# Counting node degrees in the attention sums instead of the first experts, with a ring of four PSUM banks

**Profiler page.** How to read it: one execution, slowest core, us unless ns; L and a number is a source line. 1 busy time by engine, 2 the same in 40 slices (tenths; PEclk the granted TensorE clock), 3 DMA queues, 4 the chain that set the end, 5 groups by cost and what they waited for, 6 DMA issues and landing times. The chain is left out here.

```text
span 6228.8 us, 96525 instructions
## 1 busy us (share of the span) xinstructions
PE 4335.6 (70%) x21956; PEld 3581.3 (57%) x21957; DVE 2990.9 (48%) x7116; ACT 2164.7 (35%) x4754; POOL 2952.3 (47%) x3173
## 2 busy tenths in 40 slices
PE   4666662877998677666776666776677767677578
PEld 3444441766887566555665555665566656566555
DVE  3444437664223455454554544555445554445644
ACT  1111112751222344443444334443344434444311
POOL 2444441962332555535555355553555535555233
PEclk8777775987999888888888888888888887888779
DMA  4445452853665344434443344443444434344332
GB/s 151 150 151 163 144 160 75 231 149 118 181 184 163 113 121 121 114 93 117 120 121 107 94 117 116 121 115 95 112 115 120 120 96 116 110 116 121 98 104 94
DMA packets 429274, 782.78 MB, mean 126 GB/s; under 512 B 212508, under 2 KB 269456, under 8 KB 411943
## 3 DMA queue, kind: packets, MB, share of 16 engines
q0 software_dynamic: 136704, 360.53, 21.2%
q1 hardware_dynamic: 282535, 404.21, 21.1%
q10 hardware_dynamic: 9984, 17.47, 0.9%
HBM read 669.16 MB, written 114.48 MB: 126 GB/s over the span
## 5 line engine op out<-in xcount | busy, mean ns | idle before, releaser
L1928 POOL DMA_INDIRECT g_g<-xl_table,g_idx x2080 | 1977.1, 951 | 1577.3 <-issue 1084.0
L1972 PE MATMUL g_b<-g_onehot,g_msg 128*128 128x128 f32 x8320 | 1374.7, 318 | 904.7 <-DVE agg L2060 358.1
L1972 PEld LDWEIGHTS g_b<-g_onehot,g_msg 128*128 128x128 f32 x8320 | 1291.2, 228 | 1129.9 <-DVE agg L2060 835.0
L2060 DVE TENSOR_TENSOR agg<-agg,g_b 128x256 f32 x2080 | 868.1, 417 | 1320.9 <-remote 774.0
L1959 PE MATMUL g_b<-g_we,g_ea 128*128 128x256 f32 x4160 | 1300.0, 443 | 179.0 <-DVE g_msg L2047 120.4
L2031 ACT ACTIVATE g_msg<-g_msg 128x512 f32<-128x512 f32 x1040 | 651.1, 626 | 1145.8 <-DVE g_msg L2047 1090.1
L1959 PEld LDWEIGHTS g_b<-g_we,g_ea 128*128 128x128 f32 x4160 | 849.3, 227 | 298.1 <-DVE g_msg L2047 147.5
L2047 DVE TENSOR_TENSOR g_msg<-g_g,g_b 128x512 f32<-128x512 f32 x1040 | 710.9, 684 | 500.9 <-DMA ex_b<-in_f_b 250.9
L533 PE MATMUL sc_pe_h<-ae_h_rows,sc_onehot 128*128 x1664 | 510.2, 458 | 304.9 <-DVE sc_prod L638 272.2
L501 POOL DMA_INDIRECT sc_g<-h_table,sc_idx x416 | 401.5, 965 | 470.9 <-DVE sc_alpha L630 349.3
L533 PEld LDWEIGHTS sc_pe_h<-ae_h_rows,sc_onehot 128*128 128x128 f32 x1664 | 349.7, 221 | 419.2 <-issue 359.1
(11 more groups left out here) (307 smaller groups left out, 3684.4 us busy)
## 6 DMA issues: line engine op xcount, KB each, us to landing
g_ea<-in_ea SPq DMA_DIRECT2D x260, 512.0 KB
ex_w<-in_f_w SPq DMA_DIRECT2D x80, 1024.0 KB
e_rows<-sc_g SPq DMA_DIRECT2D x52, 1088.0 KB
at_g<-e_rows SPq DMA_DIRECT2D x104, 544.0 KB, 4.5
g_g<-xl_table,g_idx POOLq DMA_INDIRECT x2080
xl_table<-g_rows SPq DMA_DIRECT2D x25, 640.0 KB, 4.0
sc_rel<-rel_row ACTq DMA_DIRECT2D x52, 256.0 KB
sc_g<-h_table,sc_idx POOLq DMA_INDIRECT x416
```

Source lines behind the costliest of these rows:

```text
L1928: nc.gpsimd.indirect_dma_start(out=g.g[:, j, :], out_offset=None, in_=k.xl_table[:, :], in_offset=bass.IndirectOffsetOnAxis(ap=g.idx[:, q, ...
L1972: last = nc.tensor.matmul(ps[u % (SB // 2)][:, at:at + P], g.msg[:, j, b * P:(b + 1) * P], g.onehot[:, j, :], start=True, stop=True)
L2060: nc.vector.tensor_tensor(window, window, ps[u % (SB // 2)][:, i * D:(i + 1) * D] .rearrange("p (b n) -> p b n", b=K), ALU.add).then_inc(g ...
```

**Timings so far.**

| what | us |
|---|---|
| median of 3 runs | 6238.01 (6228.51 to 6242.86) |
| profiled execution, its own time | 6230.56 |
| its span in the trace | 6228.8 |
| TensorE busy, whole span | 4335.6 (70%) |
| VectorE busy | 2990.9 (48%) |
| ScalarE busy | 2164.7 (35%) |
| GpSimd busy | 2952.3 (47%) |
| products of the attention sums (L858), first and last start | 1084.4 and 1356.7 |
| counting matmuls (L1460), first and last start | 1502.6 and 1976.4 |

**Computes.**

```python
# first graph network: attention, summed at each edge's destination
attn = ex / jnp.maximum(denom[dst], 1e-10)
out = jax.ops.segment_sum(h_src * attn[..., None], dst, num_segments=n)
...
# first mixture: two experts of eight for each node
h = jax.nn.relu(jnp.einsum('bsd,hd->bsh', x, W1[e]) + b1[e])
y = jnp.einsum('bsh,dh->bsd', h, W2[e]) + b2[e]
...
# second graph network: how many edges leave each node
deg = jnp.zeros((n,), input_feature.dtype).at[row].add(1.0) + 1.0
dinv = deg ** (-0.5)
```

**Change tried.** The one-hots of the sources and the counting matmuls leave the first experts and go into the attention sums, four edge tiles at a time: VectorE makes them after every fourth addition, one set ahead, and TensorE counts them after the first pair of each four tiles. The sources come from `src_all`, which is already in SBUF, instead of a load of their own. The counting needs a PSUM bank, and the sums' ring goes from eight banks to four. The last round of TensorE and VectorE is written out behind the loop.

```diff
-    ROUNDS = 2
+    ROUNDS, RING = 2, 4
...
-        ps = [bank(f"ps{u}") for u in range(PAIRS)]
+        hi, lo = sb("hi", [P, ET], I32), sb("lo", [P, ET], I32)
+        tile_hot, place_hot = sb("tile_hot", [P, 2, 4, NT], BF16), sb("place_hot", [P, 2, 4, P], BF16)
+        ps = [bank(f"ps{u}") for u in range(RING)]
+        ps_deg = bank("ps_deg")
...
         @block.tensor
...
+            def count(n, r, final):
+
+                pe.wait_ge(hot_src, n * 2 + 2)
+                for j in range(4):
+                    last = nc.tensor.matmul(ps_deg[0:NT, 0:P], tile_hot[:, r, j, :], place_hot[:, r, j, :],
+                                            start=False, stop=final and j == 3)
+                last.then_inc(counted, 1)
...
-                            last = nc.tensor.matmul(ps[u][:, at:at + P], msg[:, j, b * P:(b + 1) * P],
+                            last = nc.tensor.matmul(ps[u % RING][:, at:at + P], msg[:, j, b * P:(b + 1) * P],
                                                     onehot[:, j, :], start=True, stop=True)
                     last.then_inc(summed, 2)
+                    if u % 2 == 0:
+                        count(it * QUADS + v, v % 2, final and v == QUADS - 1)
...
         @block.vector
...
-            dve.sem_inc(added, BODY)
+            dve.sem_inc(added, 2 * RING)
+            dve.wait_ge(halved, 2)
+
+            def hot_sources(n, r):
+
+                dve.wait_ge(counted, n)
+                cols = bass.ds(n * 4, 4)
+                for of, to, width in ((hi, tile_hot, NT), (lo, place_hot, P)):
+                    shape = [P, 4, width]
+                    v.tensor_tensor(to[:, r, :, :], k.iota_row[:, 0:width].unsqueeze(1).broadcast_to(shape),
+                                    of[:, cols].unsqueeze(2).broadcast_to(shape), ALU.is_equal).then_inc(hot_src, 1)
...
                 for j in range(BODY):
                     if j >= LAG or not first:
                         add_tile(it * BODY + j - LAG, (j - LAG) % BODY, bases[j])
...
+                    if j % 4 == 3 and j < BODY - 1:
+                        hot_sources(it * QUADS + j // 4 + 1, (j // 4 + 1) % 2)
+                    if j == BODY - 1 and not final:
+                        hot_sources((it + 1) * QUADS, 0)
...
+            dve.wait_ge(counted, ET // 4 + 1)
+            v.tensor_scalar(k.deg[:], ps_deg[0:NT, 0:P], 1.0, None, ALU.add).then_inc(deg_out, 1)
...
 def experts(k, ffn):
...
-    DEG = ET // ffn.groups
...
-                for j in range(DEG):
-                    last = nc.tensor.matmul(ps_deg[0:NT, 0:P], tile_hot[:, s, j, :], place_hot[:, s, j, :],
-                                            start=False, stop=final and s == 1 and j == DEG - 1)
...
-                    if L == 0:
-                        count(g, s, final)
...
-                if L == 0 and not (final and s):
-                    hot_sources(g + 1, 1 - s)
```

More of the change, by code:

```diff
@@ L844, in attention_sums @@
         away = sb("away", [P, 2, 4, P])
-        ps = [bank(f"ps{u}") for u in range(PAIRS)]
+        hi, lo = sb("hi", [P, ET], I32), sb("lo", [P, ET], I32)
+        tile_hot, place_hot = sb("tile_hot", [P, 2, 4, NT], BF16), sb("place_hot", [P, 2, 4, P], BF16)
+        ps = [bank(f"ps{u}") for u in range(RING)]
+        ps_deg = bank("ps_deg")
         rows_in = [sem(f"rows_in{v}") for v in range(QUADS)]
         attn_in = [sem(f"attn_in{n}") for n in range(2 * ROUNDS)]
-        weighted, unit, distance, hot, summed, added = map(sem, (
-            "weighted", "unit", "distance", "hot", "summed", "added"))
+        weighted, unit, distance, hot, summed, added, halved, blank, hot_src, counted, deg_out = map(sem, (
+            "weighted", "unit", "distance", "hot", "summed", "added", "halved", "blank", "hot_src", "counted", "deg_out"))
         block = c.enter_context(nc.Block())
@@ L926, in _, with body @@
         def _(pe):
+            def count(n, r, final):
[4 more added lines that the diff above has]
+                last.then_inc(counted, 1)
             pe.sem_inc(summed, BODY)
-            with pe.Fori(0, ITERS) as it:
+            pe.wait_ge(blank, 2)
+            nc.tensor.matmul(ps_deg[0:NT, 0:P], tile_hot[:, 1, 0, :], place_hot[:, 1, 0, :], start=True, stop=False
+                             ).then_inc(counted, 1)
+            def body(it, final):
                 for u in range(PAIRS):
@@ L938, in _ @@
                             at = j % 2 * D + b * P
-                            last = nc.tensor.matmul(ps[u][:, at:at + P], msg[:, j, b * P:(b + 1) * P],
+                            last = nc.tensor.matmul(ps[u % RING][:, at:at + P], msg[:, j, b * P:(b + 1) * P],
                                                     onehot[:, j, :], start=True, stop=True)
                     last.then_inc(summed, 2)
+                    if u % 2 == 0:
+                        count(it * QUADS + v, v % 2, final and v == QUADS - 1)
+            with pe.Fori(0, ITERS - 1) as it:
+                body(it, False)
+            body(ITERS - 1, True)
         @block.vector
@@ L947, in _ @@
             nc.vector.memset(one[:], 1.0).then_inc(unit, 1)
-            dve.sem_inc(added, BODY)
+            v = nc.vector
+            v.tensor_scalar(hi[:], k.src_all[:, 0:ET], 7, None, ALU.arith_shift_right).then_inc(halved, 1)
+            v.tensor_scalar(lo[:], k.src_all[:, 0:ET], P - 1, None, ALU.bitwise_and).then_inc(halved, 1)
+            v.memset(tile_hot[:, 1, 0, :], 0.0).then_inc(blank, 1)
+            v.memset(place_hot[:, 1, 0, :], 0.0).then_inc(blank, 1)
+            dve.sem_inc(added, 2 * RING)
[7 more added lines that the diff above has]
+                                    of[:, cols].unsqueeze(2).broadcast_to(shape), ALU.is_equal).then_inc(hot_src, 1)
             def add_tile(n, j, base):
@@ L953, in add_tile, with body @@
                 dve.wait_ge(summed, n - j % 2 + 2 + BODY)
-                dve.wait_ge(added, n + BODY)
-                nc.vector.tensor_tensor(window, window, ps[j // 2][:, j % 2 * D:(j % 2 + 1) * D]
+                dve.wait_ge(added, n + 2 * RING)
+                nc.vector.tensor_tensor(window, window, ps[j // 2 % RING][:, j % 2 * D:(j % 2 + 1) * D]
                                         .rearrange("p (b n) -> p b n", b=K), ALU.add).then_inc(added, 1)
-            def body(it, first):
+            def body(it, first, final):
                 bases = lagging_bases(k, dve, base_regs, it * BODY)
@@ L962, in body @@
                         add_tile(it * BODY + j - LAG, (j - LAG) % BODY, bases[j])
-            body(0, True)
-            with dve.Fori(1, ITERS) as it:
-                body(it, False)
+                    if j % 4 == 3 and j < BODY - 1:
+                        hot_sources(it * QUADS + j // 4 + 1, (j // 4 + 1) % 2)
+                    if j == BODY - 1 and not final:
+                        hot_sources((it + 1) * QUADS, 0)
+            hot_sources(0, 0)
+            dve.wait_ge(counted, 1)
+            body(0, True, False)
+            with dve.Fori(1, ITERS - 1) as it:
+                body(it, False, False)
+            body(ITERS - 1, False, True)
             for i, base in enumerate(lagging_bases(k, dve, base_regs[0:LAG], ET)):
                 add_tile(ET - LAG + i, BODY - LAG + i, base)
-            dve.wait_ge(added, ET + BODY)
+            dve.wait_ge(counted, ET // 4 + 1)
+            v.tensor_scalar(k.deg[:], ps_deg[0:NT, 0:P], 1.0, None, ALU.add).then_inc(deg_out, 1)
+            dve.wait_ge(deg_out, 1)
+            dve.wait_ge(added, ET + 2 * RING)
 class Experts:
@@ L1430, in load @@
                 sp.dma_start(b2[:, s, :], of_b2).then_inc(w_in[s], 16)
-            if L == 0:
-                sp.dma_start(src[:], a["src_cols"]).then_inc(src_in, 16)
             for s in range(2):
@@ L1454, in turn @@
                     last.then_inc(turned, 1)
-            def count(g, s, final):
-                pe.wait_ge(hot_src, g * 2 + 2)
-                for j in range(DEG):
-                    last = nc.tensor.matmul(ps_deg[0:NT, 0:P], tile_hot[:, s, j, :], place_hot[:, s, j, :],
-                                            start=False, stop=final and s == 1 and j == DEG - 1)
-                last.then_inc(counted, 1)
             def pair(it, final):
@@ L1489, in _ @@
             on_tensor(pe, yp[1])
[L1490 to L1493, removed]
             turn(0, 0, 0)
@@ L1529, in _ @@
             v.memset(xb[:], 0.0).then_inc(ready, 1)
[L1530 to L1533, removed]
+            if L == 1:
                 v.memset(xr[:], 0.0).then_inc(ready, 1)
@@ L1547, in ask_x @@
                 v.tensor_copy(of_x[:, s, :], k.slot_node[:, bass.ds(g * B, B)]).then_inc(asked_x, 1)
[L1549 to L1556, removed]
             def replace(n, t):
@@ L1619, in _ @@
                 group(PAIRS - 1, s, False, True)
[L1620 to L1623, removed]
         @block.gpsimd
```

**Estimate beforehand.** The prediction took VectorE to bound the attention sums and TensorE the experts: 6238 + 65 for one-hots in the sums - 27 for counting leaving the experts = 6276 us, given as 6275, range 6246 to 6305.

**Effect.** Change in run time: +1.3%.

The changed kernel took 6314.47 us (median of 10 runs, 6287.27 to 6332.76) where the kernel before, timed beside it, took 6232.8: a ratio of 1.0128, 95% interval 1.0105 to 1.0151, or 80 us more. The profiled execution took 6278.09 us (span 6276.3), 36 us less than the median and 9 less than the shortest of those ten. Its span is 47.5 us above the one before, so part of the measured loss has to be looked for outside this one trace.

The account below looks back on a forecast made before the run.

Parts of the forecast that it names:

- VectorE sets the pace of the sums, so its new work goes on the path: Attention sums: VectorE bounds them, TensorE idling 15.6 us for its additions, so four-tile one-hots lengthen its path 104 times.
- The rival, that GpSimd's pace would leave VectorE enough slack: Sums: GpSimd's products set the pace, VectorE's slack absorbs all but 10 us; 6221 us. Chances: faster 0.08, within 0.2% 0.12.
- 65 us more in the sums: Sums: one-hot pairs at 0.96 us, partly hidden in gaps, add about 2.5 us per 16 tiles; 100 us with nothing hidden.
- 27 us back from the experts: Experts: TensorE bounds them; removing 28.7 us of counting matmuls without idle time before them gives 27 after overlap at seams.
- Four banks are enough: Sums: four banks hold eight tiles, enough while VectorE is the slower side.
- Everything else stays as it was: Stages outside sums and experts: unspoken; the sum 6238 + 65 - 27 has no term for them.

**Why the forecast of 6275 us fell short.**

Main cause of the loss: VectorE's one-hots in the attention sums. They put 137 us of work on the engine that sets this stage, and made it 69 us longer (290.9 to 359.7). With the counting matmuls left out and the one-hots kept the stage was still 356.4 us; with four banks alone it was 284.3. The experts gave back 17 us. That makes 52 of the measured 80 us, against a forecast of 38. The other 28 (14 to 42 by the interval of the ratio) are not in the stages that the change touches, as those two repeat within 1 us in three traces of the changed kernel and its moved forms.

What failed of the forecast are two steps: the 27 us credited for the counting leaving the experts, which were 17, and the untouched stages, for which the sum had no term and in which some 28 us were lost. The first is explained, the cause of the second is open.

- **VectorE sets the pace of the sums, so its new work goes on the path.** Right for the changed kernel: VectorE's idle time for TensorE was 6 us over the whole stage. The rival, that GpSimd's pace would leave VectorE enough slack to take up all of the one-hots but 10 us, was wrong. The margin is narrow, though. In the kernel before, between 1240 and 1340 us, VectorE also idled 24.8 us for TensorE, which the forecast did not mention beside TensorE's 15.6 for VectorE. And with the counting matmuls left out and the one-hots kept, the one-hots took 15 us less but the stage only 3, as VectorE then idled 39 us for TensorE and TensorE 76 for GpSimd.
- **65 us more in the sums.** 69 were measured, but by luck: two misses cancel. A pair of one-hots was to take 0.96 us by a line through the wider forms of the experts; it took 1.32 on average, 137 us in all instead of 100. The experts' forms ran while GpSimd only issued transfers and multiplied no tiles. In the sums both inputs of a one-hot lie in SBUF and GpSimd multiplies tiles from SBUF, and the two hold each other up: the same instruction took 1.10 us in the 70 cases where a product was running as it started and 0.69 in the 34 others, and GpSimd's products took up to 1062 ns where the median is 617. With one input moved to PSUM every wide one-hot took 0.68 us, no product over 633 ns, and the sums 333.0 us. The Trainium skill, page SBUF — State Buffer, section Who interferes with whom, states that a VectorE instruction with two SBUF inputs contends with a GpSimd instruction that reads SBUF; the traces agree. So the one-hots without contention are worth 42 us of the stage (290.9 to 333.0), and the contention the other 27. The other miss had the opposite sign: 35 us were to be hidden in gaps, and 68 were (137 less 69). VectorE's idle time before additions fell by 46 us, and the recorded spans of a one-hot and its neighbours overlap by about 0.1 us each time, 23 us in all. The forecast's own terms give less than it wrote: four pairs of 0.96 us less three or four gaps of 0.2 and less 0.9 are 2.1 to 2.3 us in 16 tiles, 55 to 61 us in all, and not 2.5 and 65.
- **27 us back from the experts.** This step failed on its size: 17 came back. The 28.7 us of counting had no idle time before them, but they filled a wait that shows only once they are gone: TensorE now waits for ScalarE's last activation before the second weights. A group went from 15.28 us to 14.72. Leaving the counting out altogether, with the sums as they were, gave the same 17.
- **Four banks are enough.** Right: the kernel before with its ring cut to four banks and nothing else changed took 0.9995 of its time (0.9965 to 1.0025).
- **Everything else stays as it was.** This step failed. It was not spoken of: the sum has no term for the untouched stages, and with the experts' 10 us they put the time out of the range. One thing that did change there is known. VectorE's code ahead of the graph layers grew by some 70 instructions. The loop over the layers then no longer stays loaded: its instructions are loaded again at each of the last three layers, five loads a time, and VectorE waits 10.9 us for them at the three starts. The same displacement, put into the kernel before by 71 idle-time memsets and nothing else, cost 0.8% (0.48 to 1.09), 49 us; moved by 128 or 256, with no added loads, the kernel before took 0.9984 and 1.0016 of its time. So the mechanism is real and large enough. The Trainium skill, page Runtime: NRT & Kernel Launch, section Instruction fetch mechanics, states that a taken branch to code outside the loaded window forces a fetch before execution goes on; the loads and the idle time at the layer loop's start agree.
- **What stays open.** That the loads are what cost the changed kernel its 28 us is not shown. When its code was moved so that the added loads vanished (from 46 to 31 and 33), it still took 1.0128 and 1.0116 times the time before, about 28 and 21 us above what the sums and the experts explain (-2 to 59 and 2 to 40 by their intervals). Its graph layers ran 3830.3 and 3806.9 us in those traces, against 3784 to 3794 in four traces of the kernel before and its variants without added loads. The kernel that counts nothing and has the sums as before, with 45 loads, also took about 26 us more than its stages explain, so the open part may go with the counting leaving the experts and not with the sums. Whether the code of TensorE, which the change also moved, or of another engine has a part was not tried. How 8 us of direct waiting turn into 78 us of longer layers, in the kernel before moved by 71, is not shown either: no engine is busier, all wait longer.

**What to carry to other kernels.**

Before work is moved to an engine, ask not only whether that engine has room in the busy shares but whether it sets the stage, and take the new instruction's price from a stretch where the same neighbours run; here the price from a stage where GpSimd multiplied nothing was too low by 0.36 us in 1.32 for VectorE's one-hots with two SBUF inputs. Work taken off an engine without idle time gives back only as much as the next wait behind it allows (here 17 us of 28.7), so look for what the removed stretch covered. And when an edit changes the length of the code ahead of a long outer loop, compare the loads of instructions in the two profiles before a difference in untouched stages is put down to noise.

**What the runs showed of the hardware.**

- A VectorE comparison of 128x512 elements with both inputs in SBUF took 0.69 us when no product of GpSimd was running as it started (34 cases) and 1.10 when one was that multiplied tiles from SBUF (70 cases). With one input in PSUM it took 0.68 at all times, also in the 73 cases that started during a product, and GpSimd's longest product fell from 1062 ns to 633.
- An outer loop of about 300 VectorE instructions (inner loop counted once) was loaded once when it stood in one place, and again at each of the last three passes when it stood 71 instructions later; moved by 128 and 256 it was again loaded once. A load in that queue is 8 KB (0.25 MB in 31 packets). The loads kept VectorE idle for 3.6 us a pass, but the kernel lost 49 us (30 to 68).
- Executions of one and the same kernel spread over 1.3% (6188.92 to 6269.23 us in 17 runs of the kernel before), and TensorE's granted clock in the graph layers alternates between 1.2 and 2.4 GHz with a mean of 0.83 of the higher. A single trace can't resolve 30 us: the changed kernel's was 36 us below its median.
